# Attention and a mixture-of-experts layer on one core: GpSimd's row copies dealt out between the norms, and one set of transposes moved into a product

## The chip, the cores and the metric

The kernel runs on one core of a Trainium2 chip. The metric is device time in microseconds (us) of one execution, as the median of several. TensorE is PE in the profile (its weight loads PEld), VectorE DVE, ScalarE ACT, GpSimd POOL and SyncE SP.

## The reference

Two layers on x of shape (2, 1024, 128), each with a residual and a norm around it:

```python
q, k, v = (x @ W.T).reshape(B, S, 16, 8).transpose(0, 2, 1, 3)   # for Wq, Wk, Wv
attn = softmax(einsum('bhsd,bhtd->bhst', q, k) * scale) + rel_bias
out = layernorm(einsum('bhst,bhtd->bhsd', attn, v)) * ln_gamma + ln_beta
x1 = layernorm(x + out)
logits = xf @ Wr.T;  topk_vals, topk_idx = top_k(logits, 2)      # 8 experts
sort_idx = argsort(idx_flat);  perm = xf[sort_idx // 2]
chunks = perm.reshape(8, 512, 128)                               # 8 chunks of 512 rows
h = gelu(einsum('ecd,edf->ecf', chunks, W1))
eo = einsum('ecf,efd->ecd', h, W2)
y = layernorm(x1 + zeros.at[rev].add(eo * sw[:, None]))
```

## The kernel before

**Attention.** The 2048 tokens are worked in five iterations, `ITS`: iterations 0, 1 and 2 hold four tiles of 128 tokens, iterations 3 and 4 two. Each iteration has four units of four heads, so there are 20 units. For each group of scores PE makes a product into one of three score buffers (L822, `score_group`), ACT takes the exponential of 128x1024 numbers (L700, output `probs`), and PE multiplies it with the values (L833, `value_chunk`). The group that PE scores is three ahead of the one whose exponential it waits for (`BUFS`). After a unit DVE copies its result (`copy_unit`, L1297) and PE turns it (`turn_outputs`, L851) during the second chunk of the next unit.

**Norms and routing.** Everything that follows an iteration is done while PE and ACT work on the next iteration's units. DVE makes the statistics of the first norm (`center`), POOL the inverse roots (`inverse_roots`, L575, output `rstd`), DVE the first norm and the statistics of the second (`first_norm`), POOL the inverse roots again, DVE the second norm (`second_norm`, L1328). In iterations of four tiles DVE's order is center, first_norm, second_norm, then `read_unit` of the next iteration's first unit, whose `copy_unit` PE's `turn_outputs` waits for. Then come the logits, the choice of two experts and each token's row in a table sorted by expert (`take_ranks`, which signals `rows_ready`).

**Two tables.** POOL copies each tile's rows to two tables in HBM with indirect DMAs, two per tile. `by_rank` (L589, `send`) serves chunks 1 to 7 of the experts' work and `first_rows` (L580, `send_first`) chunk 0. `first_rows` has to be filled with zeros first: POOL issues one DMA of 8448 KB (L631, signals `first_zeroed`) at the end of iteration 0. The copies of an iteration to `first_rows` are made an iteration late. The last iteration's rows don't go there; PE places them itself. POOL's list of instructions is in program order, so a wait holds everything behind it.

**Experts.** PE's order for chunk c is: first product (L1061, four products into four PSUM slots), the turning of the rows of the chunk after (`turn_rows`, L1031), second product (L1066). DVE copies the turned rows (`copy_rows`, L1550), and the next chunk's first product waits for that (`xg_copied`).

Of the kernel before, what the change touches and what calls it, by code (L numbers as in the profile page):

```python
# [27 lines left out]
FC = FF // P  # L28
# [23 lines left out]
LAST = ITERS - 1  # L52
# [47 lines left out]
def build(nc, x_rows, x_t, w_qkv_t, bias_toeplitz, bias_last, gamma, beta, wr_t, w1, w2, out):  # L100
    ctx = ExitStack()
    with ctx:
# [6 lines left out]
        def sem(name):  # L109
            return ctx.enter_context(nc.semaphore(name))  # L110
# [137 lines left out]
        first_zeroed = sem("first_zeroed")  # L248
# [133 lines left out]
        def sum_of(at, n):  # L382
            return next(SLOTS[i][:, 0:n * E] for first, _, i in SUMS if first == at)
# [4 lines left out]
        def settle(engine):  # L388
            engine.sem_inc(settled, 1)
# [102 lines left out]
        def _(pool):  # L492
# [81 lines left out]
            def inverse_roots(n):  # L574
                nc.gpsimd.tensor_tensor(rstd[:, 0:n], var_eps[:, 0:n], expo[:, 0:n], ALU.pow).then_inc(rstd_ready, 1)  # L575

            def send_first(rows):

                for k, t in rows:
                    pool.indirect_dma_start(out=first_rows, in_=pay[0][:, t, 0:E], in_offset=None,  # L580
                                            out_offset=bass.IndirectOffsetOnAxis(ap=row_idx[:, k, t:t + 1], axis=0)
                                            ).then_inc(first_sent, 16)

            def rows_of(it):
                _, first, nt = ITS[it]
                return [(k, t) for k in range(2) for t in range(first, first + nt)]

            def send(k, t):
                pool.indirect_dma_start(out=by_rank, in_=pay[k][:, t, :], in_offset=None,  # L589
                                        out_offset=bass.IndirectOffsetOnAxis(ap=row_idx[:, k, t:t + 1], axis=0)  # L590
                                        ).then_inc(rows_sent, 16)

            for it, (_, first, nt) in enumerate(ITS):
                rows = rows_of(it)
                for k in range(2):
                    pool.wait_ge(var_ready, it * 2 + k + 1)
                    settle(pool)
                    inverse_roots(nt)
                if it == 0:
                    pool.wait_ge(corr_ready, B * NG)  # L600
                    nc.gpsimd.memset(toep[:].rearrange("p h c -> p (h c)"), ONES_PAIR).then_inc(k_filled, 1)
                pool.wait_ge(x1_ready, it + 1)
                settle(pool)
                tiles = slice(first, first + nt)
                nc.gpsimd.tensor_copy(pay[1][:, tiles, 0:E], pay[0][:, tiles, 0:E]).then_inc(pay_copied, 1)
                pool.wait_ge(pay_copied, it + 1)
                if it > 0:

                    pool.wait_ge(first_zeroed, 16)
                    send_first(rows_of(it - 1)[0 if it < LAST else -1:])  # L610
                pool.wait_ge(rows_ready, it + 1)
                pool.wait_ge(rank_zeroed, 16)
                if it == LAST:
                    pool.wait_ge(heads_loaded, 16)
                settle(pool)
                for k, t in rows[:2]:
                    send(k, t)
                if it == LAST:

                    pool.wait_ge(slots_known, 1)  # L620
                    pool.wait_ge(first_sent, 2 * LAST_TOKENS * 16)
                    pool.indirect_dma_start(out=first_xg, out_offset=None, in_=first_rows,
                                            in_offset=bass.IndirectOffsetOnAxis(ap=slot_row[:, 0:1], axis=0)
                                            ).then_inc(first_gathered, 16)
                for k, t in rows[2:]:
                    send(k, t)
                if it == 0:

                    for half in range(2):
                        pool.wait_ge(k_loaded[1][half], 96)  # L630
                    pool.dma_start(first_rows.rearrange("(p f r) d -> p f (r d)", p=P, r=BLOCK),  # L631
                                   xg[0].rearrange("p t n -> p (t n)")[:, 0:BLOCK * E].unsqueeze(1).broadcast_to([P, NE * NR // (BLOCK * P), BLOCK * E])
                                   ).then_inc(first_zeroed, 16)
                if it == LAST - 1:
                    send_first(rows[:-1])

# [135 lines left out]
        def _(pe):  # L774
# [52 lines left out]
            def value_chunk(m):  # L827
                u, c = m // KC, m % KC
                (b, _, nt), grp = ITS[u // ITER_UNITS], u % NG
                for hh in range(GH):  # L830
                    h = GH * grp + hh
                    i, at = hh // nt, (CHUNK_AT[m] + hh % nt) % RING
                    last = nc.tensor.matmul(bank[OW * hh:OW * hh + VW, u % 2, 0:nt * P],  # L833
                                            v_aug[:, b * KC + c, h * VW:(h + 1) * VW],
                                            probs[:, at, i * nt * P:(i + 1) * nt * P],
                                            start=(c == 0), stop=(c == KC - 1), skip_group_check=True)
                if c == KC - 1:
                    last.then_inc(unit_done, 1)
# [189 lines left out]
            def turn_rows(c):  # L1028
                pe.wait_ge(gathered[c], 16)
                for t in range(BLOCK):  # L1030
                    last = nc.tensor.transpose(bank[:, c % 2, t * P:(t + 1) * P], xg[c][:, t, 0:E], ident[:])  # L1031
                last.then_inc(xg_turned, 1)
# [20 lines left out]
            def first_product(c, parts):  # L1053
                if c == 0:
                    pe.wait_ge(half_copied, 1)
                pe.wait_ge(w1_loaded[c % 2], 16 * (c // 2 + 1))
                pe.wait_ge(xg_copied, c + 1)
                for f in parts:
                    if c > 0:
                        pe.wait_ge(gelu_done, (c - 1) * FC + f + 1)  # L1060
                    nc.tensor.matmul(SLOTS[f], w1_g[c % 2][:, f * P:(f + 1) * P], xg_t[c % 2], start=True, stop=True  # L1061
                                     ).then_inc(hidden_ready, 1)
# [32 lines left out]
            def second_products(c):  # L1095
                pe.wait_ge(w2_loaded[c % 2], 16 * (c // 2 + 1))
                pe.wait_ge(gelu_done, (c + 1) * FC)
                if c >= 2:
                    pe.wait_ge(y_ready, piece(c - 2, BLOCK - 1))
                if c >= HALVED:  # L1100

                    pe.wait_ge(xg_copied, c + 2)
                for t in range(BLOCK):
                    if c == 0 and t == BLOCK // 2:
                        turn_rows(1)
                    last = second_product(c, result_slot(c, t), t)
                    if t == BLOCK - 1 or piece(c, t + 1) > piece(c, t):
                        last.then_inc(chunk_done, 1)


            second_products(0)
            first_product(1, range(FC))
            turn_rows(2)

            for c in range(1, NE - 2):
                first_product(c + 1, range(FC))
# [41 lines left out]
        def _(dve):  # L1158
# [140 lines left out]
            def take_unit(u):  # L1299
                i, (_, first, nt) = u % 2, ITS[u // ITER_UNITS]  # L1300
                dve.wait_ge(out_turned, u + 1)
                turned = bank[:, i, 0:nt * P].rearrange("p (t h w) -> p t h w", t=nt, w=OW)
                own(nc.vector.reciprocal(rden[:, 0:nt], turned[:, :, :, D]))  # L1303
                cols = slice(u % NG * GH * D, (u % NG + 1) * GH * D)
                nc.vector.tensor_tensor(attn[:, 0:nt, cols].rearrange("p t (h d) -> p t h d", d=D), turned[:, :, :, 0:D],
                                        rden[:, 0:nt].unsqueeze(3).broadcast_to([P, nt, GH, D]), ALU.mult).then_inc(out_read, 1)
                if u // ITER_UNITS == LAST:
                    dve.wait_ge(out_read, u + 1)
                    own(nc.vector.tensor_tensor(attn[:, 0:nt, cols], attn[:, 0:nt, cols], bias_out[:, first:first + nt, cols],
                                                ALU.add))  # L1310
# [315 lines left out]
```

## Time and profile before

| | us |
|---|---|
| median of 3 runs (lowest, highest) | 370.28 (369.18, 371.13) |
| the profiled execution, its own time | 368.9 |
| its span in the trace | 367.2 |
| ACT busy | 271.9 (74%) |
| PE busy | 331.9 (90%) |
| POOL busy | 140.7 (38%) |
| DVE busy | 139.3 (38%) |

All times of the trace count from the start of the span. The 1.7 us between the span and the execution's own time lie outside the instructions. The attention takes roughly the first 257 us, the experts' products run from 279 to 340 us, and the last norm ends the kernel. "Busy" shares are means over stages that have different limits.

### The profile page before, as it was taken

Reading aid. Unit: us, or ns where it says so; the run is one execution under the profiler, and the core shown is the slowest. Engines: PE = TensorE matmul, PEld = TensorE weight load, DVE = VectorE, ACT = ScalarE, POOL = GpSimd, SP = SyncE. Lnnn points to the kernel's source line nnn. Section 1 sums busy time; section 2 is a strip of 40 time slices with the busy share of each in tenths; the row PEclk is TensorE's granted clock in tenths of the full one; section 3 lists DMA queues with packets and bytes.
Section 4 is the critical chain, followed back from the end, with each engine's and each line's share of the span. In section 5 each row is a group of like instructions: output and inputs, shape, how many; then the busy total and the mean of one; then the engine's idle time right before and its main releaser. Section 6 shows DMA issues by size and latency. Waiting matters only on the chain.

```text
span 367.2 us, 6823 instructions
## 1 busy us (share of the span) xinstructions
PE 331.9 (90%) x2746; PEld 135.0 (37%) x2749; DVE 139.3 (38%) x528; ACT 271.9 (74%) x328; POOL 140.7 (38%) x164
## 2 busy tenths in 40 slices
PE   7699999999999999999999999998378999999670
PEld 4332222222232222122222343343235567779330
DVE  6652125537733215613201751443481222232061
ACT  4589999999999999999999999997123333222032
POOL 9400340001500450207260267547565555557331
PEclk9989999999999999999999999999659999999995
DMA  5767449900270039991010001101112823222343
GB/s 158 192 201 191 130 174 377 387 23 3 69 192 6 30 126 363 350 342 53 14 53 2 2 30 59 32 23 52 37 51 77 256 89 101 94 95 83 119 158 98
DMA packets 24445, 44.90 MB, mean 122 GB/s; under 512 B 3165, under 2 KB 15580, under 8 KB 24284
## 3 DMA queue, kind: packets, MB, share of 16 engines
q0 software_dynamic: 8432, 27.48, 21.6%
q1 hardware_dynamic: 15548, 16.24, 14.9%
q10 hardware_dynamic: 432, 0.72, 0.6%
q8 instruction: 22, 0.36, 0.4%
q14 instruction: 11, 0.09, 0.1%
HBM read 13.39 MB, written 24.75 MB: 104 GB/s over the span
## 4 chain that ended last, share of the span: by engine, by line
ACT 43%; PE 38%; POOL 8%; DVE 3%; issue 3%; DMA 3%; ACTq 0%; DVEq 0%; POOLq 0%; SPq 0%
ACT probs L700 42%; PE bank L833 9%; PE s L1066 7%; PE s L1061 7%; PE s L822 6%; POOL first_rows L580 3%; PE bank L843 1%; PE bank L864 1%; POOL by_rank L589 1%; DMA v_aug<-by_slot 1%; PE bank L1066 1%; DMA k_all<-part 1%; PE s L1126 1%; POOL k_all L500 1%; DVE stats L1318 1%
## 5 line engine op out<-in xcount | busy, mean ns | idle before, releaser
L700 ACT ACTIVATE probs<-s 128x1024 f32<-128x1024 f32 x256 | 236.1, 1173 | 3.8 <-PE s L822 3.8
L833 PE MATMUL bank<-probs,v_aug 128*16 128x512 f32 (+1 forms) x1280 | 134.8, 511 | 0.5 <-ACT probs L700 0.3
L822 PE MATMUL s<-q_all,toep 64*128 64x256 bf16 (+1 forms) x384 | 45.9, 311 | 2.7 <-ACT probs L700 0.2
L589 POOL DMA_INDIRECT by_rank<-pay,row_idx x32 | 31.0, 969 | 43.2 <-DVE pay L1410 34.3
L822 PE MATMUL s<-q_all,k_all 64*128 64x512 bf16 x256 | 41.2, 388 | 3.1 <-DMA k_all<-part 2.2
L833 PEld LDWEIGHTS bank<-probs,v_aug 128*16 128x16 f32 x1280 | 24.6, 95 | 47.6 <-issue 40.7
L759 ACT ACTIVATE probs<-s 128x512 f32<-128x512 f32 x28 | 16.7, 597 | 31.4 <-PE s L1061 31.4
L655 POOL DMA_INDIRECT by_slot<-xt_sb,meta_to x32 | 30.7, 959 | 22.7 <-DVE xt_sb L1553 15.3
L575 POOL TENSOR_TENSOR rstd<-var_eps,expo 128x4 f32<-128x4 f32 (+1 forms) x10 | 9.0, 901 | 77.3 <-DVE var_eps L1324 77.3
L580 POOL DMA_INDIRECT first_rows<-pay,row_idx x28 | 27.3, 973 | 18.3 <-DMA first_rows<-xg 9.8
L822 PEld LDWEIGHTS s<-q_all,toep 64*128 64x128 bf16 x384 | 13.3, 94 | 47.6 <-ACT probs L700 37.8
L1066 PE MATMUL s<-w_g,probs 128*128 128x128 f32 x224 | 26.6, 276 | 0.8 <-ACT probs L759 0.8
L1066 PEld LDWEIGHTS s<-w_g,probs 128*128 128x128 f32 x224 | 25.8, 192 | 1.6 <-issue 1.6
L1061 PE MATMUL s<-xt_sb,w_g 128*128 128x512 f32 x56 | 25.3, 595 | 1.0 <-issue 0.8
L822 PEld LDWEIGHTS s<-q_all,k_all 64*128 64x128 bf16 x256 | 9.0, 94 | 40.7 <-ACT probs L700 33.2
L1303 DVE RECIPROCAL rden<-bank 128x16 f32<-128x16 f32 (+1 forms) x20 | 4.8, 238 | 46.8 <-PE bank L851 46.8
L768 ACT ACTIVATE pay<-s,shift,rstd 128x128 f32<-128x128 f32 x14 | 5.2, 458 | 18.0 <-DVE shift L1585 17.8
L1297 DVE COPY out_t<-bank 128x512 f32<-128x512 f32 (+1 forms) x20 | 11.6, 580 | 18.2 <-PE bank L833 17.8
L1550 DVE COPY xt_sb<-bank 128x512 f32<-128x512 f32 (+1 forms) x8 | 5.3, 658 | 27.8 <-PE bank L1031 26.0
L1061 PEld LDWEIGHTS s<-xt_sb,w_g 128*128 128x128 f32 x56 | 10.1, 191 | 11.7 <-issue 11.1
L851 PE MATMUL bank<-ident,out_t 128*128 128x128 f32 x64 | 11.4, 290 | 0.6 <-DVE out_t L1297 0.6
L851 PEld LDWEIGHTS bank<-ident,out_t 128*128 128x128 f32 x64 | 6.6, 140 | 12.1 <-issue 10.2
(228 smaller groups left out, 313.6 us busy)
## 6 DMA issues: line engine op xcount, KB each, us to landing
by_rank<-xg POOLq DMA_DIRECT2D x1, 8580.0 KB, 27.5
first_rows<-xg POOLq DMA_DIRECT2D x1, 8448.0 KB, 31.0
w_g<-in_w SPq DMA_DIRECT2D x16, 256.0 KB, 4.0
q_all<-part SPq DMA_DIRECT2D x24, 128.0 KB, 5.2
toep<-in_bias_toeplitz SPq DMA_DIRECT2D x1, 2048.0 KB, 9.9
v_aug<-by_slot SPq DMA_DIRECT2D x4, 512.0 KB, 5.4
toep<-part SPq DMA_DIRECT2D x12, 128.0 KB, 2.5
k_all<-part SPq DMA_DIRECT2D x9, 128.0 KB, 2.8
```

Of the source, the lines that this page charges most:

```text
L575: nc.gpsimd.tensor_tensor(rstd[:, 0:n], var_eps[:, 0:n], expo[:, 0:n], ALU.pow).then_inc(rstd_ready, 1)
L580: pool.indirect_dma_start(out=first_rows, in_=pay[0][:, t, 0:E], in_offset=None, out_offset=bass.IndirectOffsetOnAxis(ap=row_idx[:, k, t:t ...
L589: pool.indirect_dma_start(out=by_rank, in_=pay[k][:, t, :], in_offset=None, out_offset=bass.IndirectOffsetOnAxis(ap=row_idx[:, k, t:t + 1] ...
L655: pool.indirect_dma_start(out=by_slot, in_=y_g[c % 2][:, t, :], in_offset=None, out_offset=bass.IndirectOffsetOnAxis(ap=meta_to[:, c, t:t ...
L700: return nc.scalar.activation(probs[:, at:at + GROUP, :], GROUPS[g % BUFS], ACT.Exp, scale=SCALE)
L759: nc.scalar.activation(h_t[c % 2][:, f, :], SLOTS[f], ACT.Gelu).then_inc(gelu_done, 1)
L822: last = nc.tensor.matmul(GROUPS[g % BUFS][:, j, i * nt * P:(i + 1) * nt * P], k_set[b][rows, pair, c * P:(c + 1) * P], q_all[rows, pair, ...
L833: last = nc.tensor.matmul(bank[OW * hh:OW * hh + VW, u % 2, 0:nt * P], v_aug[:, b * KC + c, h * VW:(h + 1) * VW], probs[:, at, i * nt * P: ...
L851: last = nc.tensor.transpose(bank[:, i, st * P:(st + 1) * P], out_t[i][:, st * P:(st + 1) * P], ident[:])
L1061: nc.tensor.matmul(SLOTS[f], w1_g[c % 2][:, f * P:(f + 1) * P], xg_t[c % 2], start=True, stop=True).then_inc(hidden_ready, 1)
L1066: last = nc.tensor.matmul(slot[:, t * P:(t + 1) * P], h_t[c % 2][:, f, t * P:(t + 1) * P], w2_g[c % 2][:, f, :], start=(f == 0), stop=(f = ...
L1297: nc.vector.tensor_copy(out_t[i][:, 0:nt * P], bank[:, i, 0:nt * P]).then_inc(out_copied, 1)
```

## The change

It has three edits. The first deals POOL's copies to `first_rows` out: `BETWEEN` gives for each iteration how many are sent after the first and after the second inverse roots, and the rest are sent after the copy of `pay`. The wait for `first_zeroed` moves into the loop over the two inverse roots. The second edit sends, in iteration 3, two of that iteration's own four copies at the end and leaves two to iteration 4 (before: three and one). The third makes PE turn chunk 2's rows between the two halves of chunk 1's first product.

```diff
+            BETWEEN = {1: (0, 0), 2: (2, 2), 3: (1, 4), 4: (1, 0)}
...
                 rows = rows_of(it)
+                held = rows_of(it - 1)[2 if it == LAST else 0:] if it > 0 else []
                 for k in range(2):
                     pool.wait_ge(var_ready, it * 2 + k + 1)
                     settle(pool)
                     inverse_roots(nt)
+
+                    if it > 0:
+                        pool.wait_ge(first_zeroed, 16)
+                        send_first(held[:BETWEEN[it][k]])
+                        held = held[BETWEEN[it][k]:]
...
                 pool.wait_ge(pay_copied, it + 1)
-                if it > 0:
-
-                    pool.wait_ge(first_zeroed, 16)
-                    send_first(rows_of(it - 1)[0 if it < LAST else -1:])
+                send_first(held)
                 pool.wait_ge(rows_ready, it + 1)
...
                 if it == LAST - 1:
-                    send_first(rows[:-1])
+                    send_first(rows[:2])
...
             second_products(0)
-            first_product(1, range(FC))
+            first_product(1, range(FC // 2))
             turn_rows(2)
+            first_product(1, range(FC // 2, FC))
```

On POOL, from the fill's issue (L631) to the first copy of iteration 2's norms, the program before has these instructions; the second of the two inverse roots (L575) of iteration 1 waits for `var_ready` alone, and the first copy to `first_rows` (L580) waits for the fill:

```order
L631 DMA first_rows<-xg 4224x1x512 [waits k_loaded11,k_loaded10]
L575 TENSOR_TENSOR rstd<-var_eps,expo 128x4 [waits var_ready] x2
L605 COPY pay<-pay 128x4x128 [waits x1_ready]
L580 DMA first_rows<-pay,row_idx 16896x128 [waits first_zeroed,pay_copied]
L580 DMA first_rows<-pay,row_idx 16896x128 x7
L589 DMA by_rank<-pay,row_idx 16896x130 [waits rows_ready,rank_zeroed]
```

In the changed program the same place reads (its lines are 3 to 6 further down):

```order
L637 DMA first_rows<-xg 4224x1x512 [waits k_loaded11,k_loaded10]
L575 TENSOR_TENSOR rstd<-var_eps,expo 128x4 [waits var_ready]
L575 TENSOR_TENSOR rstd<-var_eps,expo 128x4 [waits first_zeroed,var_ready]
L614 COPY pay<-pay 128x4x128 [waits first_zeroed,x1_ready]
L580 DMA first_rows<-pay,row_idx 16896x128 [waits pay_copied]
L580 DMA first_rows<-pay,row_idx 16896x128 x7
```

The wait for the fill has moved from the first copy to the second inverse roots of iteration 1.

On POOL, from iteration 3's inverse roots (128x2) to those of iteration 4, the program before has:

```order
L575 TENSOR_TENSOR rstd<-var_eps,expo 128x2 [waits var_ready] x2
L605 COPY pay<-pay 128x2x128 [waits x1_ready]
L580 DMA first_rows<-pay,row_idx 16896x128 [waits first_zeroed,pay_copied]
L580 DMA first_rows<-pay,row_idx 16896x128 x7
L589 DMA by_rank<-pay,row_idx 16896x130 [waits rows_ready,rank_zeroed]
L589 DMA by_rank<-pay,row_idx 16896x130 x3
L580 DMA first_rows<-pay,row_idx 16896x128 x3
L575 TENSOR_TENSOR rstd<-var_eps,expo 128x2 [waits var_ready] x2
```

and the changed program:

```order
L575 TENSOR_TENSOR rstd<-var_eps,expo 128x2 [waits var_ready]
L580 DMA first_rows<-pay,row_idx 16896x128 [waits first_zeroed]
L575 TENSOR_TENSOR rstd<-var_eps,expo 128x2 [waits var_ready]
L580 DMA first_rows<-pay,row_idx 16896x128 [waits first_zeroed]
L580 DMA first_rows<-pay,row_idx 16896x128 x3
L614 COPY pay<-pay 128x2x128 [waits x1_ready]
L580 DMA first_rows<-pay,row_idx 16896x128 [waits pay_copied]
L580 DMA first_rows<-pay,row_idx 16896x128 x2
L592 DMA by_rank<-pay,row_idx 16896x130 [waits rows_ready,rank_zeroed]
L592 DMA by_rank<-pay,row_idx 16896x130 x3
L580 DMA first_rows<-pay,row_idx 16896x128 x2
L575 TENSOR_TENSOR rstd<-var_eps,expo 128x2 [waits var_ready]
```

Five of the eight late copies now stand around the second inverse roots, ahead of the copy of `pay`, and two instead of three stand between the last copies to `by_rank` and iteration 4's first inverse roots.

On PE, from chunk 1's first product to chunk 2's, the changed program has the following rows; before, the two rows of L1037 (there L1031) stood behind all four products of L1067 (there L1061):

```order
L1067 MATMUL s<-xt_sb,w_g 128x512 [waits gelu_done,xg_copied,w1_loaded1]
L1067 MATMUL s<-xt_sb,w_g 128x512 [waits gelu_done]
L1037 MATMUL bank<-ident,xg 128x128 [waits gathered2]
L1037 MATMUL bank<-ident,xg 128x128 x3
L1067 MATMUL s<-xt_sb,w_g 128x512 [waits gelu_done,xg_copied,w1_loaded1]
L1067 MATMUL s<-xt_sb,w_g 128x512 [waits gelu_done]
L1067 MATMUL s<-xt_sb,w_g 128x512 [waits gelu_done,xg_copied,w1_loaded0]
```

The turning of chunk 2's rows has moved up by two products.

## Rows read from the trace of the kernel before

**Rows 1.** The page: shares of the chain that ended last, by engine.

```profile
ACT 43%; PE 38%; POOL 8%; DVE 3%; issue 3%; DMA 3%; ACTq 0%; DVEq 0%; POOLq 0%; SPq 0%
```

**Rows 2.** The chain that ended last, in order of time: start, length, what.

```profile
114.71 58.67 ACT probs L700 x64
173.46 33.01 ACT probs L700 x36
```

**Rows 3.** POOL's timeline, iteration 1: start, length, instruction, [idle before, releaser].

```profile
132.81 1.86 POOL L631 DMA_DIRECT2D first_rows<-xg  x1
...
151.79 1.01 POOL L575 TENSOR_TENSOR rstd<-var_eps,expo 128x4 f32<-128x4 f32 x1 [3.06 <-DVE var_eps L1324]
...
164.54 1.09 POOL L580 DMA_INDIRECT first_rows<-pay,row_idx  x1 [9.80 <-DMA first_rows<-xg]
...
181.49 0.96 POOL L589 DMA_INDIRECT by_rank<-pay,row_idx  x1 [7.01 <-DVE pay L1410]
```

**Rows 4.** The fill's issue (L631), and POOL in windows: busy, clock, DMA share, GB/s.

```profile
DMA to landing us min/median/max: 31.0/31.0/31.0
```
```profile
140.00:145.00 5.00, 0.00 (x0) 1.00 1.01 362
```

**Rows 5.** DVE's timeline, the second norm of iteration 1 and what follows.

```profile
152.83 1.12 DVE L1328 TENSOR_SCALAR pay<-y_ln,mv,rstd 128x128 f32<-128x128 f32 x4 [1.22 <-POOL rstd L575]
153.87 0.69 DVE L1297 COPY out_t<-bank 128x512 f32<-128x512 f32 x1
```

**Rows 6.** PE's timeline around the turning of unit 8's outputs.

```profile
154.57 0.92 PE L822 MATMUL s<-q_all,toep 64*128 64x512 bf16 x4
155.42 1.05 PE L833 MATMUL bank<-probs,v_aug 128*16 128x512 f32 x8
156.40 0.66 PE L851 MATMUL bank<-ident,out_t 128*128 128x128 f32 x4
156.99 0.61 PE L822 MATMUL s<-q_all,toep 64*128 64x512 bf16 x4
```

**Rows 7.** ACT's timeline, the exponentials of 114 to 173 us.

```profile
114.46 58.92 ACT L700 ACTIVATE probs<-s 128x1024 f32<-128x1024 f32 x64
```

**Rows 8.** PE in windows: length, PE busy, granted clock, DMA share, GB/s.

```profile
256.80:259.00 2.20, 0.00 (x0) 1.00 0.18 61
...
259.90:261.00 1.10, 0.14 (x1) 0.50 0.21 67
...
269.70:273.50 3.80, 3.80 (x14) 0.50 0.12 39
```

**Rows 9.** POOL's timeline, the inverse roots of iterations 2 to 4.

```profile
204.64 1.04 POOL L575 TENSOR_TENSOR rstd<-var_eps,expo 128x4 f32<-128x4 f32 x1 [13.36 <-DVE var_eps L1324]
208.82 1.01 POOL L575 TENSOR_TENSOR rstd<-var_eps,expo 128x4 f32<-128x4 f32 x1 [3.14 <-DVE var_eps L1324]
...
236.78 0.70 POOL L575 TENSOR_TENSOR rstd<-var_eps,expo 128x2 f32<-128x2 f32 x1 [2.26 <-DVE var_eps L1324]
...
260.58 0.96 POOL L580 DMA_INDIRECT first_rows<-pay,row_idx  x1 [0.30 <-issue]
261.56 0.74 POOL L575 TENSOR_TENSOR rstd<-var_eps,expo 128x2 f32<-128x2 f32 x1
264.31 0.70 POOL L575 TENSOR_TENSOR rstd<-var_eps,expo 128x2 f32<-128x2 f32 x1 [2.01 <-DVE var_eps L1324]
```

**Rows 10.** DVE's timeline: iteration 3's weights (`rows_ready`), iteration 4's statistics.

```profile
249.80 0.16 DVE L1410 TENSOR_TENSOR pay<-pay,e_gap 128x2 f32<-128x2 f32 x1
...
258.48 0.17 DVE L1324 TENSOR_SCALAR var_eps<-mv 128x2 f32<-128x2 f32 x1
```

**Rows 11.** The chain around chunk 2's first product, then DVE's timeline there.

```profile
291.20 0.83 issue
```
```profile
291.23 0.69 DVE L1550 COPY xt_sb<-bank 128x512 f32<-128x512 f32 x1 [4.97 <-PE bank L1031]
```

**Rows 12.** The gather of chunk 2: POOL's timeline, and its landing.

```profile
283.44 0.95 POOL L649 DMA_INDIRECT xg<-by_rank,slot_row  x1 [0.30 <-issue]
```
```profile
DMA to landing us min/median/max: 3.6/3.6/3.6
```

## The prediction, made before the changed kernel had run

> **What bounds the kernel now.** I read the page first. Its chain of waits is 43% ACT and 38% PE [rows 1]. In order of time the chain shows where each holds: from 73 to 206 us it is ACT's exponentials without a gap, 58.67 us for 64 of them and 33.01 us for 36 [rows 2]. ACT's timeline says the same, 58.92 / 64 = 0.92 us apiece [rows 7]. Whatever makes ACT wait between 115 and 206 us therefore moves the end one for one. Later the chain changes hands. At the end of the attention it lies on POOL, whose copies end where the last iteration's first inverse roots start at 261.56 [rows 9]. In the experts' part it is PE, with one gap of 0.83 us ahead of chunk 2's first product [rows 11].
>
> **Part 1a: the moved wait.** The order of POOL's instructions shows that iteration 1's second inverse roots now also wait for the fill, though `BETWEEN` sends nothing there. Before, they ran at 151.79; the fill was issued at 132.81 and took 31.0 us to land, at 163.8, and the first copy behind it started at 164.54 [rows 3, 4]. The start of the roots is bounded by these two; I take 164.2, as the issue of an indirect copy has its own few tenths. They are 12.4 us late.
>
> Who is behind them: DVE's second norm waits for these roots and started at 152.83, and the copy of unit 8's result stands behind it in DVE's order and ended at 154.56, which is 2.77 us from the roots' start [rows 3, 5]. So that copy ends at 167.0, and PE, which took the turning of unit 8's outputs at 156.40, takes it at 167.05 [rows 6]. PE is 10.65 us late, with the scores queued behind. The cover of the stall is the 1.84 us that PE had in hand; it is spent in that number.
>
> ACT has up to three groups in hand. The pair of scores at 154.57 includes a wait for ACT and is over before 155.42, so at about 155.2 three groups were ready, 3 x 0.92 = 2.76 us of work: ACT runs dry at about 157.95 [rows 6, 7]. The first new scores come after the turning (156.99 - 156.40 = 0.59) and half of a pair of scores (155.42 - 154.57 is stretched by its wait; the row at 156.99 is 0.61 long, so 0.54 pitch and 0.27 for the half): 0.86 us after PE resumes, if its clock is full. That is 167.9, and ACT has lost 9.95 us.
>
> PE's clock: with PE idle from 256.8 its granted clock was still 1.00, and 0.50 (1.2 GHz of 2.4) from 259.9, 3.1 us later; it stayed there until the end of 3.8 us of unbroken work at 269.7 to 273.5 [rows 8]. An idle of 10.65 us should bring the same. At half clock the first scores come 1.72 us after PE resumes, 0.86 later. ACT then works 1.84 us on two groups, to 3.56. PE needs 0.59 + 0.54 + 0.98 + 0.27 = 2.38 us of full-clock work for the scores of the next pair (0.98 is 156.40 - 155.42); 1.9 of it are done in the 3.8 us at half clock and the rest is done at 4.28. ACT waits 0.72 us more. The sum for part 1a is 9.95 + 0.86 + 0.72 = 11.5 us. The bounds are 9.2 (roots at the landing, clock full, a few tenths more in hand) and 12.5 (roots at 164.54, half clock for some tenths longer).
>
> The Trainium skill's page "TensorE: Matmul & The Clock Gate", section "What's actually happening", says that the throttled clock is the default and that activity releases it. By this rule the stall costs the idle time and a slow restart, as in the rows; without it the term would be 9.95.
>
> The rest of iteration 1 just moves along: POOL's copies to `by_rank` had 7.01 us of idle ahead of them at 181.49 [rows 3], so eight copies later than before still find the room.
>
> **Part 1b: the copies dealt out.** A copy is 0.96 us with 0.30 ahead of it, 1.26 apiece [rows 9]. In times of before: the gap between iteration 2's two roots is 208.82 - 205.68 = 3.14 us, and two copies (2.5 to 2.7) fit. Iteration 3's two roots have 2.26 us between them, one copy fits. Four more follow at 237.5 and end at 242.6, the rest ends at about 247; then the four of `by_rank` wait for DVE's weights (249.80, plus some tenths as before) and end at 255.6, two more copies at 258.1. DVE's statistics for the last iteration are ready at 258.65 [rows 10]. The roots that stood at 261.56 start at about 258.8: 2.76 us saved. The last iteration's two roots have 2.01 us between them, and the one copy put there takes 1.3 to 1.7, so it is hidden. What is late next is DVE's own chain, which gives the bound: no more than 2.9 can be had here. If one of the gaps is missed, a copy of 1.26 comes back, so 1.5 is the lower bound. This part lies on PE's idle stretch after the attention, and the chain from these roots to the experts is PE, ACT and DVE in turn, so it is passed on.
>
> **Part 1c: three and one become two and two.** That is the copy counted in 1b; it costs nothing by itself.
>
> **Part 2: the turning.** Chunk 2's gather was issued at 283.44 and had landed 3.6 us later, at 287.0 [rows 12]. The half of chunk 1's product is over at about 289.0 (287.3 plus half of the 3.4 that the page gives it), so PE doesn't wait for it. DVE then copies at 289.5 instead of 291.23 and is done about 1 us before chunk 2's product wants the rows [rows 11]. The gap of 0.83 us goes. The lower bound is 0, if another wait of that product (weights, a Gelu) came only little earlier.
>
> **The sum.** + 11.5 - 2.8 - 0.8 = + 7.9 us. The profiled execution has a span of 367.2 and a time of 368.9, so it would become 376.8. The median of the runs is 370.28, 1.4 above that execution; I predict against the median: 378.2 us.
>
> **Rivals.**
> - The stall as above, likeliest, 0.86. Its own range is 370.28 + 9.2 - 2.9 - 0.8 = 375.8 to 370.28 + 12.5 - 1.5 - 0 = 381.3.
> - The other side: the fill lands early enough in a run. Then the wait costs nothing and the two gains stay, 370.28 - 3.6 = 366.7 us. PE had 1.84 us in hand at the turning, and ACT, dry at 157.95, got scores at 157.26, 0.7 more. So the fill would have to land by 151.8 + 2.5 = 154.3, 21.5 us after its issue. Against it: 31.0 us in the row, with the DMA engines at 1.01 of their time and 362 GB/s in the middle of it, where the weights' loads share them [rows 4]. I give it 0.04. The Trainium skill's page "DMA: Bandwidth & Descriptors", section "Anatomy of one DMA", has a fit of 2.0 us plus the bytes at 436 GB/s; for the 8448 KB that would be an estimated 21.8 us, which is this rival. The trace's 31.0 decides against it.
> - The stall comes and the gains don't: a copy between two roots delays the second ones, and the delay runs through DVE to PE and ACT as in 1a, or the fewer copies at the end only uncover DVE. Then 370.28 + 11.5 = 381.8. For it: the gaps of 2.26 and 2.01 leave only some tenths. Against it: a miss by tenths costs tenths. Chance 0.06.
> - The stall is taken back later, since POOL and DVE have idle time. Only ACT's idle time could do that, and there is none from 115 to 206 us [rows 2]. What could shrink is 1a's clock term, which would give 376.6, inside the range. For more than that, down to 374, 0.04.
>
> **The numbers.** The predicted time is 378.2. The range is 375.3 to 381.0: it holds most of the first case, and leaves out the fast rival and most of the third and fourth. A change of 0.5% (1.85 us) is about what can be told from none here. Faster 0.04, within 0.5% 0.01, slower 0.95.
>
> **What would show it.** In the changed profile iteration 1's second inverse roots start at 164 and are released by the fill's DMA; PE stands still from 156.4 to 167, ACT from 158 to 168.8, with a second short gap behind; the granted clock is 0.5 from about 160 to 171. The same instructions at the end of the attention come 11.5 us later, and the last iteration's first roots only 8.8 us later, at about 270.3, released by DVE. No gap stands ahead of chunk 2's first product. The prediction is wrong if the second roots don't carry the fill's wait on the chip, if the fill takes well under 31 us, or if ACT finds more than three groups to live on.

## The result and the profile after

The changed kernel's median is 379.14 us (4 runs, 378.16 to 379.27) against 370.49 us for the kernel before in the same session: a ratio of 1.0232, 95% interval 1.0199 to 1.0266, or 8.65 us slower. A second measurement (e11 below) gave 379.09 us and 1.0253 (1.0228 to 1.0279). The time lies inside the predicted range of 375.3 to 381.0, 0.9 us above the predicted value.

The page of the changed kernel shows the place at once. These are three rows of its section of 40 slices (9.4 us each): PE's busy tenths, ACT's, and the clock granted to PE.

```profile
PE   7789999999999999629999999999669999999760
...
ACT  2699999999999999708999999999413334222022
PEclk9999999999999999958999999999868999999996
```

Slices 17 and 18 (151 to 170 us) hold a hole in PE, a hole in ACT behind it, and a dip of the clock. The wait view of 150 to 185 us names it (total, times, longest):

```profile
POOL rstd L575 <- DMA first_rows<-xg: 15.3, 1, 15.3
DVE pay L1335 <- POOL rstd L575: 13.5, 1, 13.5
ACT probs L706 <- PE s L828: 12.0, 3, 10.8
...
PE bank L857 <- DVE out_t L1304: 10.4, 1, 10.4
```

The chain can be read from top to bottom: the fill, POOL's second inverse roots, DVE's second norm, and, behind the norm in DVE's order, the copy that PE waits for. ACT lives on PE's scores. POOL's timeline and the fill's landing answer [rows 3, 4]:

```profile
133.49 1.86 POOL L637 DMA_DIRECT2D first_rows<-xg  x1
...
164.76 1.01 POOL L575 TENSOR_TENSOR rstd<-var_eps,expo 128x4 f32<-128x4 f32 x1 [15.32 <-DMA first_rows<-xg]
```
```profile
DMA to landing us min/median/max: 31.1/31.1/31.1
```

DVE's and PE's timelines, for [rows 5] and [rows 6]:

```profile
165.80 1.11 DVE L1335 TENSOR_SCALAR pay<-y_ln,mv,rstd 128x128 f32<-128x128 f32 x4 [13.49 <-POOL rstd L575]
166.83 0.68 DVE L1304 COPY out_t<-bank 128x512 f32<-128x512 f32 x1
```
```profile
156.11 1.05 PE L839 MATMUL bank<-probs,v_aug 128*16 128x512 f32 x8
167.57 1.11 PE L857 MATMUL bank<-ident,out_t 128*128 128x128 f32 x4 [10.40 <-DVE out_t L1304]
168.61 1.04 PE L828 MATMUL s<-q_all,toep 64*128 64x512 bf16 x4
169.58 1.91 PE L839 MATMUL bank<-probs,v_aug 128*16 128x512 f32 x8
```

After 10.40 us of idle time, PE's turning takes 1.11 us where it took 0.66 [rows 6], and the product with the values 1.91 where it took 1.05. PE in windows (PE busy, granted clock, DMA share, GB/s) shows why, as in [rows 8]:

```profile
161.00:162.00 1.00, 0.00 (x0) 1.00 1.04 409
162.00:167.00 5.00, 0.00 (x0) 0.51 0.61 197
...
171.00:172.00 1.00, 1.00 (x8) 0.50 0.06 16
172.00:173.00 1.00, 1.00 (x12) 0.85 0.20 66
```

The clock was at half (1.2 GHz) from about 162 to 172.3 us. ACT's timeline, for [rows 7]:

```profile
115.06 0.34 ACT L735 ACTIVATE e_gap<-gap 128x4 f32<-128x4 f32 x1
115.16 43.33 ACT L706 ACTIVATE probs<-s 128x1024 f32<-128x1024 f32 x47
169.26 1.94 ACT L706 ACTIVATE probs<-s 128x1024 f32<-128x1024 f32 x2 [10.78 <-PE s L828]
172.07 1.94 ACT L706 ACTIVATE probs<-s 128x1024 f32<-128x1024 f32 x2 [0.87 <-PE s L828]
174.38 12.16 ACT L706 ACTIVATE probs<-s 128x1024 f32<-128x1024 f32 x13 [0.37 <-PE s L828]
186.37 0.26 ACT L735 ACTIVATE e_gap<-gap 128x4 f32<-128x4 f32 x1
```

There are three gaps, 10.78, 0.87 and 0.37 us, where before the 64 exponentials ran without one.

At the end of the attention, for [rows 9], POOL is now the one that waits:

```profile
270.25 0.96 POOL L580 DMA_INDIRECT first_rows<-pay,row_idx  x1 [0.30 <-issue]
272.01 0.72 POOL L575 TENSOR_TENSOR rstd<-var_eps,expo 128x2 f32<-128x2 f32 x1 [0.80 <-DVE var_eps L1331]
```

And in the chain around chunk 2's product, for [rows 11], no idle time is left between the second half of chunk 1's product and chunk 2's; the twelve matmuls stand as one piece:

```profile
300.45 5.15 PE s L1067 x12
```

### The profile page after: what moved, and what is told of

Same layout as the page of the kernel before. It is cut to its first block, busy times and chain, and to the rows that moved or that the text cites. A ratio compares the mean times of both kernels' runs of the same rounds, so it can differ in the third digit from the quotient of the medians.

```text
span 377.4 us, 6823 instructions
## 1 busy us (share of the span) xinstructions
PE 334.7 (89%) x2749; PEld 134.8 (36%) x2749; DVE 139.5 (37%) x528; ACT 272.4 (72%) x328; POOL 140.7 (37%) x164
## 4 chain that ended last, share of the span: by engine, by line
PE 25%; ACT 22%; DVE 3%; DMA 2%; issue 1%; POOL 1%; SPq 0%; ACTq 0%; DVEq 0%; POOLq 0%
ACT probs L706 21%; PE s L1072 7%; PE s L1067 6%; PE bank L839 3%; DMA v_aug<-by_slot 2%; PE s L828 2%; PE s L785 1%; PE bank L1072 1%; PE s L1133 1%; PE bank L1037 1%; PE bank L1047 1%; DVE stats L1325 1%; PE bank L899 1%; DMA by_slot<-xt_sb,meta_to 1%; PE bank L857 1%
## 5 line engine op out<-in xcount | busy, mean ns | idle before, releaser
L575 POOL TENSOR_TENSOR rstd<-var_eps,expo 128x4 f32<-128x4 f32 (+1 forms) x10 | 9.1, 907 | 87.5 <-DVE var_eps L1331 72.2
L661 POOL DMA_INDIRECT by_slot<-xt_sb,meta_to x32 | 30.7, 960 | 21.6 <-DVE xt_sb L1560 14.2
L580 POOL DMA_INDIRECT first_rows<-pay,row_idx x28 | 27.5, 982 | 7.9 <-issue 6.8
L1067 PE MATMUL s<-xt_sb,w_g 128*128 128x512 f32 x56 | 25.3, 594 | 0.2 <-DVE xt_sb L1557 0.2
L1067 PEld LDWEIGHTS s<-xt_sb,w_g 128*128 128x128 f32 x56 | 10.1, 190 | 10.7 <-issue 9.8
## 6 DMA issues: line engine op xcount, KB each, us to landing
first_rows<-xg POOLq DMA_DIRECT2D x1, 8448.0 KB, 31.1
```

What stands on the lines that cost most here:

```text
L661: pool.indirect_dma_start(out=by_slot, in_=y_g[c % 2][:, t, :], in_offset=None, out_offset=bass.IndirectOffsetOnAxis(ap=meta_to[:, c, t:t ...
```

## The experiments

Medians are in us; the ratio is to the kernel before, run on the same chip in the same session, with its 95% interval.

| kernel | median | ratio (interval) |
|---|---|---|
| the change | 379.14 | 1.0232 (1.0199, 1.0266) |
| e1, wait at its use | 365.91 | 0.9892 (0.9875, 0.9910) |
| e2, wait moved, nothing else | 383.34 | 1.0361 (1.0339, 1.0384) |
| e3, turning moved, nothing else | 369.22 | 0.9978 (0.9965, 0.9990) |
| e4, copies dealt out, nothing else | 367.53 | 0.9929 (0.9908, 0.9949) |
| e5, PE kept busy in the stall | 379.68 | 1.0242 (1.0204, 1.0279) |
| e6, fill issued 5 us earlier | 372.94 | 1.0102 (1.0066, 1.0137) |
| e7, fill issued 26 us earlier | 367.14 | 0.9932 (0.9913, 0.9952) |
| e8, e1 with the clock held up | 366.09 | 0.9899 (0.9884, 0.9914) |
| e9, e1 with iteration 2 as before | 366.26 | 0.9899 (0.9878, 0.9921) |
| e10, e1 with three and one | 366.73 | 0.9916 (0.9892, 0.9940) |
| e11, the change again | 379.09 | 1.0253 (1.0228, 1.0279) |
| e12, e5 again | 377.67 | 1.0202 (1.0177, 1.0227) |

**e1: the wait at its use.**

```diff
-                    if it > 0:
+                    if it > 1:
                         pool.wait_ge(first_zeroed, 16)
                         send_first(held[:BETWEEN[it][k]])
...
+                if it == 1:
+                    pool.wait_ge(first_zeroed, 16)
                 send_first(held)
```

> All three edits stay, but iteration 1 waits for the fill only behind the copy of pay, ahead of its first copy, as before the change. If the moved wait is the whole loss (my theory), the stall of 12.0 us goes and both gains stay: 3.5 us under the kernel before, about 367 us, with iteration 1's second inverse roots near 152 us and no idle time of ACT there. The rival, that copies dealt out between the norms do harm by themselves, expects a time above the kernel before.

The time is 1.08% under the kernel before, 4.0 us. POOL's and ACT's timelines of this kernel:

```profile
151.89 1.01 POOL L575 TENSOR_TENSOR rstd<-var_eps,expo 128x4 f32<-128x4 f32 x1 [3.06 <-DVE var_eps L1333]
...
164.77 1.08 POOL L580 DMA_INDIRECT first_rows<-pay,row_idx  x1 [9.94 <-DMA first_rows<-xg]
```
```profile
114.56 58.91 ACT L708 ACTIVATE probs<-s 128x1024 f32<-128x1024 f32 x64
```

POOL waits for the fill as long as in the kernel before, but behind the roots, and ACT has no gap. The whole loss is the place of one wait, and the dealt copies do no harm. No version of the study is faster; e8, e9 and e10 are not told apart from it.

**e2: the wait alone.**

```diff
                     inverse_roots(nt)
+                    if it > 0:
+                        pool.wait_ge(first_zeroed, 16)
```

> The kernel before with nothing but the wait for the fill moved into the loop over the two inverse roots; no copy and no transpose is moved. My theory: the whole stall and no gain, 12 us over the kernel before (11 to 13), about 382. The rival that the loss comes from the copies expects no change.

3.61% slower, 13.4 us with an interval from 12.5 to 14.2, above the 13 that was the upper end of what I had expected. ACT's timeline has the same gaps as the changed kernel:

```profile
169.51 1.94 ACT L702 ACTIVATE probs<-s 128x1024 f32<-128x1024 f32 x2 [10.83 <-PE s L824]
172.32 1.94 ACT L702 ACTIVATE probs<-s 128x1024 f32<-128x1024 f32 x2 [0.87 <-PE s L824]
174.85 12.16 ACT L702 ACTIVATE probs<-s 128x1024 f32<-128x1024 f32 x13 [0.60 <-PE s L824]
```

**e3 and e4: the two gains alone.** e3 is the change's third edit in the kernel before; e4 is e1 with the third edit taken back.

```diff
-            first_product(1, range(FC))
+            first_product(1, range(FC // 2))
             turn_rows(2)
+            first_product(1, range(FC // 2, FC))
```

> The kernel before with nothing but chunk 2's rows turned between the halves of chunk 1's first product. My theory: the gap of 0.83 us ahead of chunk 2's first product goes and nothing else moves, 0.8 us (0.2%) faster. The rival: another wait stands right behind it, no change.

> The copies dealt out and the two and two of the last iterations, with the wait for the fill where it was, and the turning left where it was. My theory: POOL is free when the last iteration's statistics are ready, those roots come 2.7 us sooner and 2.2 to 2.7 us of it reach the end. The rival: PE's keep-the-clock-up matmuls stand in the way of the turning that follows, and less than 1.5 us is left.

e3 is 0.22% faster, 0.8 us, the interval reaching from 0.4 to 1.3. In the traces the stretch from chunk 0's first product to POOL's last row of results is 64.47 us in the kernel before, in e2 64.47 and in e4 64.48, and 63.40 in e3, 63.41 in e1 and 63.42 in the changed kernel. So the turning gives 1.05 us each time. (The other traces with it show 63.40 to 63.43 too, but for e12 with 65.11; see there.) The gap of [rows 11] is 0.83 of it; a product that starts after a gap takes 3.67 us and one that follows on 3.44, which is the rest.

e4 is 0.71% faster, 2.6 us, with an interval from 1.9 to 3.4. The forecast of 2.2 to 2.7 holds for the time. In the traces the roots of the last iteration come as much sooner as forecast: they start at 259.17 in e4 and 258.94 in e1 instead of 261.56. Set against an instruction ahead of all this (ACT's first `e_gap`, at 114.36 in the kernel before, 114.70 in e4 and 114.47 in e1) that is 2.7 us sooner in both. Chunk 0's product starts at 277.11 and 277.15 instead of 278.63, by the same measure only 1.9 and 1.6 us sooner.

The rival was PE's matmuls of no use (L787) ahead of the turning (L895). In e1 they run here:

```profile
259.11 1.53 PE L787 MATMUL s<-q_all,ones_bf 128*128 128x512 bf16 x4 [2.24 <-DVE var_eps L1333]
260.49 0.69 PE L895 MATMUL bank<-ident,y_ln 128*128 128x128 f32 x2
```

The turning now starts as soon as those end; before, it waited 3.03 us for the norm. They take next to nothing back: PE's work before the experts starts at 267.18 in e1, 2.52 us earlier than in [rows 8], for roots that came 2.62 us earlier (in e4 2.29, for 2.39). What is missing goes behind that, to the clock, in windows of e1:

```profile
267.00:270.00 3.00, 2.85 (x13) 0.50 0.07 22
...
272.00:273.00 1.00, 1.00 (x4) 0.50 0.73 221
273.00:274.00 1.00, 1.00 (x5) 0.93 0.20 71
```

The clock comes back at 273.1, less than half a microsecond earlier than before. So 6.0 us of this work run at half clock instead of 3.8, which costs 1.1 us of the saved 2.5.

This is one execution of each kernel, though, the slowest of e1's six and one of the faster ones of the kernel before. From the last iteration's first roots to chunk 0's product the three traces without the dealt copies (the kernel before, e3, e2) show 17.07, 17.34 and 18.06 us, and the eleven with them between 17.01 (e8) and 18.47 (e5). Two traces of one and the same kernel, e5 and e12, differ there by 0.8 us. So it is not shown that the edit loses part of its gain on the way, and the times do not say so.

**e5 and e12: PE busy in the stall.** The changed kernel, with 44 matmuls whose result nobody reads.

```diff
+                if 9 * KC + 1 in OTHERS[g]:
+                    pe.wait_ge(probs_ready, g + 2)
+                    keep_clock_up(44, GROUPS[(g + 1) % BUFS][:, 0, :])
                 for m in OTHERS[g]:
```

> The changed kernel with 44 matmuls of no use, of 0.22 us each, put on PE ahead of the turning of unit 8's outputs, into a score buffer that is read already. PE then waits for nothing in the stall and ACT still runs dry. My theory: the stall's clock part (0.86 us for the first scores, 0.7 to 1.2 for the next two pairs) goes and its idle part (about 10 us) stays, so 1.6 to 2.1 us faster than the changed kernel, 8.65 - 1.9 = 6.8 us over the kernel before. The rival: the gaps behind the first come from the order of the work after an empty buffer, not from the clock; then less than 1.0 us is won.

In the trace of e5 PE's timeline, its windows and ACT's timeline are:

```profile
157.23 9.67 PE L785 MATMUL s<-q_all,ones_bf 128*128 128x512 bf16 x44
167.54 0.66 PE L857 MATMUL bank<-ident,out_t 128*128 128x128 f32 x4 [0.64 <-DVE out_t L1307]
```
```profile
167.00:168.00 1.00, 0.46 (x4) 1.00 0.00 0
```
```profile
115.19 0.35 ACT L735 ACTIVATE e_gap<-gap 128x4 f32<-128x4 f32 x1
...
168.56 15.79 ACT L706 ACTIVATE probs<-s 128x1024 f32<-128x1024 f32 x17 [9.94 <-PE s L828]
184.17 0.27 ACT L735 ACTIVATE e_gap<-gap 128x4 f32<-128x4 f32 x1
```

One gap is left, of 9.94 us, and the turning takes 0.66 us again. From the first to the second `e_gap` (L735), which stand at the two ends of these 64 exponentials, ACT takes 71.31 us in the changed kernel, 68.98 here, and 58.75 in e1. So the stall costs ACT 10.2 us by its length and 2.3 by the clock. The second and third gap come from the clock; the rival for them falls. The time, though, was no better than the changed kernel's. In the profile the end of the kernel was 2.0 us longer (26.38 us behind POOL's last row, against 24.38). Hence a second measurement, beside the changed kernel on one chip:

> The changed kernel once more, to be set against the next kernel and the one with the wait at its use on one chip: 378.5 to 379.5 us.

> The changed kernel with 44 matmuls of no use in the stall, a second time with more rounds, since its first profile showed the attention ending 2.1 us sooner but the last loads and sums 2 us longer. If the tail's length was chance, it is now 1.3 to 2.1 us faster than the changed kernel, about 377.3. If the end of the kernel takes the gain back each time, the two are equal within 0.5 us.

e12 is 377.67 us against 379.09, 1.4 us faster, with intervals that just don't meet (1.0202 up to 1.0227, 1.0253 down to 1.0228). ACT takes 68.93 us between the two `e_gap` there and 71.45 in e11, and chunk 0's product starts at 287.25 against 290.06. The profiled execution of e12, the slowest of its five, then loses most of this to two late DMAs. PE waits 1.47 us for chunk 1's rows, whose gather stood behind a copy (`tail_rows`) for which POOL waited 3.77 us and in e11 1.86. And the end is again long, 25.04 us against 24.14 for e11; PE waits 2.31 us there for the last loads, where e11 waits 1.44:

```profile
295.19 0.66 PE L1040 MATMUL bank<-ident,xg 128*128 128x128 f32 x4 [1.47 <-DMA xg<-by_rank,slot_row]
...
359.35 3.70 PE L1162 MATMUL s<-v_aug,ident 128*128 128x512 f32 x8 [2.31 <-DMA v_aug<-by_slot]
```

So the clock's part is shown on ACT in two pairs of traces. That it reaches the end of the kernel at least in part is what the second pair of measurements says; the first does not. Why the last loads came late in both profiles of this kernel stays open.

**e6 and e7: the fill earlier, the wait where the change put it.** e6 issues the fill after four of iteration 0's copies instead of eight. e7 issues it ahead of iteration 0's wait for its rows:

```diff
+                if it == 0:
+                    for half in range(2):
+                        pool.wait_ge(k_loaded[1][half], 96)
+                    pool.dma_start(first_rows..., xg[0]...).then_inc(first_zeroed, 16)
                 pool.wait_ge(rows_ready, it + 1)
...
```

The same lines are gone from their old place behind iteration 0's copies.

> The changed kernel with the fill issued after four of iteration 0's eight copies to the other table, 5.05 us earlier. If the loss hangs on the fill's landing, iteration 1's second inverse roots start near 159.7 and ACT loses 5.0 us less, and 1.6 us more if PE's shorter idle stretch of 5.4 us leaves its clock up: 2.0 to 3.6 us over the kernel before. The rival that the place of the copies matters expects no change from the changed kernel.

> The changed kernel with the wait where the change put it, but the fill issued ahead of iteration 0's wait for its rows, about 14 us or more earlier. My theory: it lands before 150 us, the moved wait costs nothing and both gains stay, as in the run with the wait at its use: 3.5 to 4 us under the kernel before. The rival: the fill now runs into the loads of the second sequence's queries and keys and makes something else late, over 368.

POOL's and ACT's timelines of e6, then POOL's of e7:

```profile
128.02 1.87 POOL L637 DMA_DIRECT2D first_rows<-xg  x1
...
159.57 1.00 POOL L575 TENSOR_TENSOR rstd<-var_eps,expo 128x4 f32<-128x4 f32 x1 [10.53 <-DMA first_rows<-xg]
```
```profile
164.07 1.94 ACT L708 ACTIVATE probs<-s 128x1024 f32<-128x1024 f32 x2 [5.98 <-PE s L830]
166.26 1.94 ACT L708 ACTIVATE probs<-s 128x1024 f32<-128x1024 f32 x2 [0.26 <-PE s L830]
168.37 12.16 ACT L708 ACTIVATE probs<-s 128x1024 f32<-128x1024 f32 x13 [0.17 <-PE s L830]
```
```profile
107.26 1.80 POOL L621 DMA_DIRECT2D first_rows<-xg  x1 [9.50 <-DMA toep<-part]
...
152.09 1.00 POOL L575 TENSOR_TENSOR rstd<-var_eps,expo 128x4 f32<-128x4 f32 x1 [3.05 <-issue]
```

The loss follows the fill: it is issued 5.5 us earlier than in the changed kernel, the roots start 5.2 us earlier, and ACT's gaps go from 12.0 to 6.4 us. e6 is 3.8 us over the kernel before by the ratio (2.4 to 5.1) and 3.0 by the medians, where 2.0 to 3.6 was expected; the clock fell in the shorter stall too. In e7 the fill took 28.2 us and had landed at 135.5, so the moved wait costs nothing, and the kernel is 0.68% faster than before (2.5 us). That is less than e1, although its wait is just as harmless; its profile has a long end again (25.46 us). This is a smaller gain than I had expected, and its cause is not settled.

**e8 to e10: what of the dealing matters.** e8 replaces the five matmuls ahead of the last turning by twelve that don't wait for the statistics; e9 sets `2: (0, 0)` in `BETWEEN`; e10 goes back to three copies and one, with `4: (0, 0)`.

```diff
-            pe.wait_ge(var_ready, 2 * LAST + 1)
-            keep_clock_up(5)
+            keep_clock_up(12)
```

> The kernel with the wait at its use, and PE's five matmuls of no use at the end of the attention replaced by twelve that don't wait for the last statistics, so that they run from 257.7 to 260.3 instead of 259.1 to 260.6. My theory: the clock is still up when the last rows are turned, and the turning starts when the norm is done: 0.5 to 1.0 us under the run with the wait at its use, about 365.2. The rival: the clock falls a little later instead, in the routing, and the difference stays under 0.4 us.

> The kernel with the wait at its use, with iteration 2's copies back in one row behind the copy of pay: only iterations 3 and 4 have copies between their inverse roots. Iteration 2's eight copies to the other table ended before iteration 3's statistics came even so, so my theory expects the same time as with iteration 2 dealt out, 366 us, 4 us under the kernel before. The rival, that iteration 2's part carries some of the gain, expects over 366.9.

> The kernel with the wait at its use, with three copies at the end of iteration 3 and one behind the last copy of pay, as in the kernel before, and none between the last two inverse roots. My theory: the copies end 1.26 us later, near 260.1 instead of 258.1 to 258.8, and the last iteration's first roots start 0.8 to 1.2 us later than in the run with two and two; 0.5 to 1.2 us more time, about 366.9. The rival: DVE's chain hides it, no difference.

e8 gives 0.9899, no different from e1's 0.9892, so the 0.5 to 1.0 us that I had expected did not come. Its clock was still full at 261 to 263 us and fell in the routing at about 263.7, which is the rival's picture. It came back at 270.6, earlier than e1's 273.1, and chunk 0's product started at 275.88, 1.3 us before e1's. But e8's profiled execution was the fastest of its five and e1's the slowest of its six, and the times don't show the difference. e9 gives 0.9899 too: dealing out iteration 2 brings nothing that shows. e10 gives 0.9916, 0.6 us more than e9; the intervals overlap. Its roots follow the third copy without a wait for DVE:

```profile
258.64 0.96 POOL L580 DMA_INDIRECT first_rows<-pay,row_idx  x1 [0.30 <-issue]
259.62 0.73 POOL L575 TENSOR_TENSOR rstd<-var_eps,expo 128x2 f32<-128x2 f32 x1
```

That is 0.4 us later than e9's 259.21, half of the least I had expected. Whether two and two is worth anything was not told apart.

## Why the prediction was right, and where it missed

- **The moved wait.** The path held: the second roots at 164.76 were released by the fill's DMA, the copy ended at 167.5, PE was idle for 10.40 us (10.65 forecast) and ACT's first gap was 10.78 (9.95 + 0.86 forecast). e2 has the loss without the edits that gain, e1 the gains without the loss, and e6 and e7 show that it hangs on the landing.
- **The clock's part was too small.** The term said 0.86 + 0.72 = 1.6 us; e5 puts it at 2.3. I had let the clock come back 3.8 us after PE resumed, as in [rows 8]. It took 4.7 (167.6 to 172.3), 5.4 in e11 and 5.3 in e2, so the second pair of scores came later, and a third gap followed that I had not seen (0.37 us, in e11 0.67). I also counted only ACT's idle time. ACT lost 12.6 us between the two `e_gap` and was idle for 12.0; two exponentials behind a gap take 1.94 us instead of 1.84, and so come to most of the rest. In all the stall costs 13.4 us alone (e2, 12.5 to 14.2), and 12.7 from the two ratios of the change and e1 (1.0232 / 0.9892 = 1.0344). The term said 11.5, with 12.5 as its bound; this is the mis-sized term of the sum.
- **The fall of the clock.** The forecast had it at half from about 160 us; it was 162.1 in the changed kernel and 159.3 in e11, the same kernel. The rows it came from were misread: PE was not idle up to 259.9, but worked again from 259.00, as this line between those of [rows 8] shows:

```profile
259.00:259.90 0.90, 0.89 (x4) 0.99 0.21 73
```

  The clock fell there after 2.2 us without work and 0.9 us of matmuls. The stall of over 10 us was long enough for this to change no term.
- **The dealt copies.** The roots at the end came free as forecast: POOL waited 0.80 us for DVE there, and they were 10.45 us later than before, not the 13.2 by which DVE's statistics were late (271.65 against 258.48 in [rows 10]). That they start 2.7 us ahead of POOL's old order is the 2.76 of the forecast. "It is passed on" holds by the times, which give the edit 2.6 us (1.9 to 3.4). In the traces of e4 and e1 1.9 and 1.6 us arrived at the experts, the rest going to the half clock, but this stretch differs by as much between traces without the edit. The two copies between iteration 2's roots fit, as computed, and brought nothing.
- **The turning.** 0.83 was forecast, 1.05 is what ten traces with the edit show against three without it, and 0.8 what e3's time shows. The refilling behind a gap was not counted.
- **The sum.** The forecast was 11.5 - 2.8 - 0.8 = 7.9. Measured with e2 and e1, it is 13.4 - 4.0 = 9.4, beside 8.65 and 9.4 in the two measurements of the change. The loss was undersized by 1.2 to 1.9 us and the gains by 0.4, so the number, 0.9 us off, is somewhat better than its terms.
- **The rivals.** The one on the other side needed a fill of 21.5 us. It took 31.1, as before. That rival's time, 366.7, is about what e1 reached by moving one wait, and e7, where the fill had landed in time, gained 2.5 us. The estimate from the fit in the Trainium skill's page "DMA: Bandwidth & Descriptors", section "Anatomy of one DMA", was 21.8 us; here the measurement decides, with 28.2 to 31.3 us in the traces of the study. The rival in which the gains don't come fell with e1.

The Trainium skill's page "TensorE: Matmul & The Clock Gate", section "What's actually happening", calls the throttled clock the default, lifted by activity. e5 agrees: with PE busy, the clock stayed at full through the same stall.

## What to carry to other kernels

When work is dealt out between instructions of an in-order engine, move each wait with the work that needs it, and ask for each pass of the loop what stands behind it: here a pass that dealt out nothing kept the wait, and a fill of 31 us stopped three other engines. A stall of the engine that feeds the bound costs its length less what is in hand, and then the restart at half clock on top. And what becomes of a gain on its way through a stretch at half clock can't be read from one pair of traces: here that stretch differed by up to 1.5 us between traces, as much as seemed to be lost.

## What the runs showed of the hardware

- In the stall PE's clock stayed full for 4.9 us after its last matmul in the changed kernel (157.2 to 162.1), for 2.0 in e11, which is the same kernel, 2.1 in e2 and 1.8 in e6. It came back 4.7 us after work resumed in the changed kernel, 5.4 in e11, 5.3 in e2, 3.0 in e6, 3.8 in [rows 8] and 6.0 in e1. A forecast that takes one of these for granted is off by 1 to 2 us.
- The 8448 KB fill took 30.9 to 31.3 us in thirteen of the fourteen traces, so its landing could be forecast to within a few tenths. In e7, where it was issued 26 us earlier, it took 28.2 us; SyncE's queue moved 0.63 MB beside it there and 1.72 MB in the kernel before. No run separates this traffic from what else differs.
